# The first product of the second pair of K projections, moved between the first two score bursts

## What was changed

The token `a_x1` now stands ahead of `b_s1`, both of them parts of TensorE. `a_mx1` and `a_my1` are VectorE's and keep their order there. TensorE's order at this place goes from `b_s0, b_s1, a_x1, a_y1` to `b_s0, a_x1, b_s1, a_y1`. No instruction is added or taken away, and no wait is changed. `a_x1` of step 0 runs before the loop, so the order changes in 47 turns.

```diff
 SCHEDULE = """...
-    b_sub0 b_s0 a_rot1 b_nrm0 a_sqx0 a_mx1 b_s1 a_my1 a_x1 a_y1 c_xb a_sqy1 c_wo w_h0 b_s2 b_sum0 b_sub1
+    b_sub0 b_s0 a_rot1 b_nrm0 a_sqx0 a_mx1 a_my1 a_x1 b_s1 a_y1 c_xb a_sqy1 c_wo w_h0 b_s2 b_sum0 b_sub1 a_norm0
...
```

More of the change, by code:

```diff
@@ L57 @@
 SCHEDULE = """b_rcq a_mx0 a_xs+1 a_vs0 a_v0 a_v1 b_rq a_my0 a_x0 a_xh+1 b_scale0 a_rot0 a_vs1 a_y0 b_lnq b_max0 a_sqy0 b_rqt
-    b_sub0 b_s0 a_rot1 b_nrm0 a_sqx0 a_mx1 b_s1 a_my1 a_x1 a_y1 c_xb a_sqy1 c_wo w_h0 b_s2 b_sum0 b_sub1
[L59 to L63, removed]
+    b_sub0 b_s0 a_rot1 b_nrm0 a_sqx0 a_mx1 a_my1 a_x1 b_s1 a_y1 c_xb a_sqy1 c_wo w_h0 b_s2 b_sum0 b_sub1 a_norm0
+    a_xl+1 w_h1 a_sqx1 b_exp0 c_xs c_zl a_rck c_mu w_l0 b_s3 c_var b_nrm1 c_zsq a_halo a_x2 a_lnk a_rot2 c_rs
+    a_rot3 a_y2 a_rh a_sqy2 b_pt0 b_pto0 b_scale1 b_pt1 c_zh b_att0 w_l2 b_max1 a_rl b_att1 a_sp0 b_pto1 a_sqx2
+    c_h0 c_zn b_exp1 a_mx2 a_sp1 a_my2 b_oto0 c_gelu0 b_sum1 b_wo a_x3 c_wl c_gelu1 a_kn0 b_pto2 c_h1 b_pt2
+    c_hm0 a_y3 a_kn1 b_xb a_mx3 a_sqy3 a_sqx3 b_pt3 c_hm1 c_wh b_att2 c_h2 a_norm1 w_h2 a_my3 c_hm2 b_att3
+    b_pto3 c_down c_gelu2 c_fin w_l1 b_oto1""".split()
 LAG = {"w": 0, "a": 0, "b": 1, "c": 2}
```

## The program it belongs to

```python
def attn_layer(x, Wqkv, qs, ksc, Wo):
    qkv = x @ Wqkv
    q, k, v = jnp.split(qkv, 3, -1)              # 16 heads of 64 each
    q = l2norm(q) * qs
    k = l2norm(k) * ksc
    q = q * cos * scale + rotate_half(q) * sin * scale
    k = k * cos * inv + rotate_half(k) * sin * inv
    # each window of 32 queries sees its own 32 keys and the 32 before
    sim = jnp.einsum('bhwie,bhwje->bhwij', bq, bk2) * QK_SCALE
    sim = jnp.where(mask, -jnp.finfo(sim.dtype).max, sim)
    attn = jax.nn.softmax(sim, -1)
    out = jnp.einsum('bhwij,bhwje->bhwie', attn, bv2)
    return out @ Wo
for i in range(6):
    x = attn_layer(shift_tokens(x), ...) + x
    x = ffn_layer(shift_tokens(x), ...) + x
```

## Baseline

| what | before |
|---|---|
| median of 3 runs | 1740.15 us |
| the profiled execution's own time | 1741.58 us |
| its span | 1739.8 us |
| TensorE matmuls busy | 1576.3 us (91%) |
| TensorE weight loads busy | 1320.1 us (76%) |
| VectorE busy | 1237.9 us (71%) |
| ScalarE busy | 1150.9 us (66%) |
| GpSimd busy | 977.4 us (56%) |
| granted TensorE clock, mean | 0.976 |

### One profiled run, no edit

How to read it: one execution, slowest core, us unless ns; L and a number is a source line. 1 busy time by engine, 2 the same in 40 slices (tenths; PEclk the granted TensorE clock), 3 DMA queues, 4 the chain that set the end, 5 groups by cost and what they waited for, 6 DMA issues and landing times. The chain is left out here.

```text
span 1739.8 us, 75993 instructions
## 1 busy us (share of the span) xinstructions
PE 1576.3 (91%) x33938; PEld 1320.1 (76%) x33938; DVE 1237.9 (71%) x1958; ACT 1150.9 (66%) x2115; POOL 977.4 (56%) x709
## 2 busy tenths in 40 slices
PE   5979899989999989899998999999999999999987
PEld 4567787778778777777787787777777778778875
DVE  7676776767677677667776776776677677677762
ACT  2246677667767767576776677776767777767654
POOL 2155565756466656555674665575565576556541
PEclk9999999999999999999999999999999999999996
DMA  4265545545554556455446534545554554554440
GB/s 131 58 194 169 136 124 164 153 150 157 167 148 129 154 158 174 119 170 148 126 147 197 159 112 152 159 133 183 172 141 119 163 152 140 165 152 131 160 126 25
DMA packets 92422, 252.95 MB, mean 145 GB/s; under 512 B 23872, under 2 KB 30144, under 8 KB 91328
## 3 DMA queue, kind: packets, MB, share of 16 engines
q1 hardware_dynamic: 92096, 248.10, 48.3%
HBM read 44.59 MB, written 2.10 MB: 27 GB/s over the span
## 5 line engine op out<-in xcount | busy, mean ns | idle before, releaser
L789 DVE SCALAR_TENSOR_TENSOR UV<-ps,veca,rope 128x512 f32<-128x512 f32 x768 | 530.9, 743 | 173.0 <-PE ps L382 168.9
L1207 POOL TENSOR_TENSOR KK<-UV 128x512 f32<-128x512 f32 x192 | 241.4, 1278 | 406.4 <-DVE UV L789 403.3
L948 ACT ACTIVATE sq<-ps 128x512 f32<-128x512 f32 (+1 forms) x400 | 227.9, 583 | 274.2 <-PE ps L382 186.6
L1207 POOL TENSOR_TENSOR Qtb<-UV 128x512 f32<-128x512 f32 x192 | 242.9, 1286 | 67.7 <-DVE UV L789 67.7
L382 PEld LDWEIGHTS ps<-PT,V 64*64 64x64 f32 x12288 | 199.7, 136 | 87.3 <-ACT PT L948 58.1
L1212 POOL TENSOR_TENSOR E<-E,mx 128x1024 f32<-128x1024 f32 x96 | 190.7, 1986 | 125.4 <-DVE mx L862 125.4
L382 PE MATMUL ps<-PT,V 64*64 64x32 f32 x12288 | 221.1, 222 | 42.4 <-ACT PT L948 38.9
L382 PE MATMUL ps<-xh,wh 128*128 128x256 f32 x768 | 246.0, 320 | 11.9 <-issue 10.3
L1221 POOL TENSOR_TENSOR E<-E,ri 128x1024 f32<-128x1024 f32 x96 | 182.7, 1903 | 92.2 <-DVE ri L868 87.2
L382 PE MATMUL ps<-xl,wh 128*128 128x256 f32 x768 | 219.1, 285 | 4.9 <-issue 4.9
L382 PE MATMUL ps<-xh,wl 128*128 128x256 f32 x768 | 219.1, 285 | 0.9 <-issue 0.9
(11 more groups left out here) (123 smaller groups left out, 3050.4 us busy)
## 6 DMA issues: line engine op xcount, KB each, us to landing
V<-Vs SPq DMA_DIRECT2D x672, 128.0 KB
KK<-KK SPq DMA_DIRECT2D x192, 256.0 KB, 2.5
Qtb<-Qtb SPq DMA_DIRECT2D x192, 256.0 KB, 2.4
rope<-in_c_rope SPq DMA_DIRECT2D x48, 512.0 KB
raw<-in_Wqkv SPq DMA_DIRECT2D x6, 1536.0 KB, 6.7
V<-Vs SPq DMA_DIRECT2D x96, 64.0 KB
V<-V SPq DMA_DIRECT2D x96, 64.0 KB, 2.0
wo<-in_Wo SPq DMA_DIRECT2D x6, 512.0 KB, 4.5
```

Source lines behind the costliest of these rows:

```text
L789: e.scalar_tensor_tensor(UV[:, p % 2, slot, :].rearrange("p (i t) -> p i t", i=2), ps[:, half, :].rearrange("p (i t) -> p i t", i=2), veca ...
L948: return e.activation(out, in_, f, **kw)
L1207: e.tensor_tensor(dst, u, v, op).then_inc(s["rot_done"], 1)
```

## On the chip

The edit cost 2.0% of the run time.

The changed kernel took 1775.41 us, the median of 4 runs (1772.43 to 1777.94), against 1740.09 us (1736.7 to 1742.23, 4 runs) of the kernel before. The ratio is 1.0204, with a 95% interval of 1.0177 to 1.0231: slower by 35.3 us, where 1773 us was forecast. The interval has 2% inside, so the direction is clear, but not whether the loss is above 2%.

A forecast was written before the change was run, and what follows sets the result against it. TensorE was taken as nearly full but also waiting on the chain from the second score burst to the zs copy; about 40 x 0.9 = 36 us, less a little slack, on 1740.09 us gave 1773 us, range 1752 to 1788.

The forecast's parts named there:

- The main cause: Second score burst to VectorE's scaling, maximum, subtraction, exponential, zs copy: the moved product starts this chain about 0.9 us later.
- the earlier product buys nothing: Moved projection product on TensorE: its VectorE reader stands behind scaling and maximum, so having it earlier gains nothing.
- Where the wait shows: TensorE's product on zs waits for ScalarE's copy, 0.80 us in the turn, 37 times, 29.3 us in all.
- The delay of 0.9 us in a turn: VectorE's scaling after the second score burst starts about 0.9 us later, and so do the zs copy and its product.
- The hole: TensorE ahead of the moved product: about 0.2 us waiting for the square that ends at 819.62.
- the cost of parting the bursts: TensorE around the moved product: second burst ends at 821.13, or 821.2 with the change between kinds of tiles.
- About 40 turns that pay fully, the others partly: Turns of the loop: those that wait now count fully, the other 10 partly, about 40 x 0.9 = 36 us.
- later slack: Behind the delayed chain in the turns: takes up a little of the 36 us.

## Review

### Why the prediction was right, and where two of its terms were not

**The main cause is shown.** The moved product makes the second score burst end later; VectorE's scaling of the scores then starts 1.17 us later in the median turn, TensorE's product on zs 1.16 us later, and the median turn grows from 32.73 to 33.91 us. The proof is a kernel in which nothing is moved and the whole pair of bursts only waits for the square that the moved product waits for: its scaling comes 1.14 us later, its turn is 33.88 us, and it took 1769.91 us against the changed kernel's 1775.41, which is 31.6 us of loss against 35.3, each above the kernel before as run beside it. With half of the product between the bursts the scaling came 0.78 us later and the turn grew by 0.81; with only the wait between them, 0.35 and 0.35. Up to this size the turn pays the delay one for one.

**That the earlier product buys nothing: right.** Its reader on VectorE stands behind the scaling and the maximum, and starts only at 842.31 us in a turn where the product is done at about 839. When the reader was moved ahead of the scaling as well, the kernel took 1817.57 us: the squares came in time, but the scores waited for VectorE, and TensorE's waits for zs went from 34.4 to 91.2 us. That also shows which link binds there: the exponential and the copy into zs, and not the squares.

**Where the wait shows: only half right.** The forecast followed one wait, that of TensorE's product on zs for its copy. In the profile this wait grew only from 29.3 to 34.4 us, while the waits for squares, one place earlier in TensorE's order, went from 9.0 to 45.4 us. Both hang on the same late scaling, so the sum wasn't hurt, but a reader who had looked for the loss under the predicted name would have found a seventh of it.

**The delay of 0.9 us in a turn: too small, 1.16 measured.** The hole, in which TensorE waits for the square ahead of the moved product, held: forecast as 0.2 us, it is 0.23. What was under-sized is the cost of parting the bursts, 0.31 us in the turn that was read, of which the forecast had 0.07. The product takes 0.82 us and not 0.72, as its first matmul is followed after 0.22 us (838.11 to 838.33) and the others after 0.12; 0.09 us more pass between the slot of its last matmul (838.81 + 0.12) and the second burst at 839.02; and the bursts take 1.58 us together, but 0.84 and 0.86 us apart. The gap of 0.09 us stands at a change from 128x128 to 64x32 tiles. The Trainium skill says on the page TensorEngine Tiling (Array Packing), under Tiling Modes, Key Properties, that a change of tiling mode drains TensorE. The 0.09 us agree with that. The slow opening of a product is something else, or not that alone: in the kernel before it is 0.22 us too where the matmul ahead has 128x128 tiles as well, in 47 products like this one:

```profile
816.07 0.39 PE L382 MATMUL ps<-wl,xh 128*128 128x512 f32 x1
816.46 0.39 PE L382 MATMUL ps<-xh,wh 128*128 128x256 f32 x1
816.68 0.28 PE L382 MATMUL ps<-xh,wl 128*128 128x256 f32 x1
```

**About 40 turns that pay fully, the others partly: wrong.** I counted the turns that showed a wait for zs in the kernel before. In fact every undisturbed turn pays, that is every turn in which TensorE waits for semaphores alone and has its full clock; at the median of 1.18 us in 47 turns that is 55.5 us. Against it 19.2 us come back in the disturbed turns, where the forecast took off only a little for later slack. The stops of TensorE for which the profile shows no semaphore went from 42.8 to 20.4 us and the mean granted clock from 0.976 to 0.982. The errors nearly cancel: too small a delay in too few turns on one side, nearly nothing that comes back on the other. The forecast added 33 us, and 35.3 us came. The forecast time was that close by luck, though the path and the direction were right.

**What stays open.** Why the stops without a semaphore shrink. In the kernel before they come about every 68 us, every second turn, up to 1330 us, and hardly any later; 12 of its 24 stand inside the bursts of small matmuls. They fell in five of the kernels that delay the burst (to between 16.2 and 24.7 us), whether the bursts are parted or not, and less in the one with the output product ahead of both (36.0 us). In the four of those five whose delay is at most 1.17 us, 19 to 28 us come back in the profiled execution, 19 to 22 by the median times. How much of it is the stops and how much the clock wasn't separated. What the stops wait for can be read from the traces; it stands in the last part.

### What to carry to other kernels

In a kernel whose fullest engine also waits in every turn, ask of each burst which semaphore it signals, and who stands behind that signal: where the engines behind that signal are the last link of the turn, as here, work put ahead of it costs its whole length in each turn, even if it has to be done anyway and the engine does nothing extra. Moving a producer earlier was worth nothing here while its consumer's place in its own engine's order stayed the same; read the consumer's row first. And count the turns by measuring turn lengths from a fixed row, not by the number of waits of one name, since a delay moves the wait to the first consumer of the chain that comes.

### What the runs showed of the hardware that was not expected

A wait added to an undisturbed turn can leave the total unchanged. With a hole of about 0.33 us between the bursts in each turn the median turn grew from 32.73 to 33.08 us, and the kernel still took 1733.61 us against 1738.59, ratio 0.9973 (0.995 to 0.9995), while in the profiled executions the stops without a semaphore fell from 42.8 to 16.2 us and the mean granted clock rose from 0.976 to 0.988.

The stops without a semaphore end when instructions arrive. The traces list transfers of the kind "instruction" on DMA queue 8, 266 in each kernel, 16,384 bytes each and 6.3 to 6.7 us apart in the mean. Of all 131 such stops in the seven kernels, 129 end 1.15 to 1.75 us after one of these transfers has landed; by chance about one in eleven would. Here are a stop of the kernel before, its idle time in brackets, and a line of its view of the transfers from 376 to 379.5 us, where one on queue 8 lands at 378.1 us:

```profile
375.69 0.28 PE L382 MATMUL ps<-xl,wh 128*128 128x256 f32 x1
379.53 0.58 PE L382 MATMUL ps<-xh,wh 128*128 128x256 f32 x1 [3.57 <-issue]
...
q8 instruction: 1, 0.02, 1.7%
```

So TensorE stood for want of its next instructions, as far as a trace can show it. No run changed these transfers, and why some come late is open.

The lower clock often follows such a stop. In the kernel before, each of the ten turns with a granted clock below 1.00 has a stop of 1.6 us or more; in the changed kernel it is six of eight. One of these stops ends at 923.1 us, and the clock stands at 0.50 soon after, as the third number from the end of this row of its view by window tells. That is the level of 1.2 GHz, where 1.00 is 2.4 GHz:

```profile
925.00:928.00 3.00, 3.00 (x16) 3.00 (x16) 3.00 (x5) 1.24 (x3) 1.90 (x2) 0.50 0.00 0
```

The clock fell in more turns, and mostly without such a stop, in two of the kernels with a later burst. With 16 matmuls of the output product ahead of both bursts, turns with a granted clock of 1.00 took 34.35 us and turns with 0.95 took 35.4 to 35.6 us; the mean clock was 0.939, and the kernel 52 us slower than I had expected from the delay alone, some 33 us of it with the clock. In one of its turns TensorE waits 2.06 us for the square, until 1127.92 us, and 0.80 us for zs, until 1129.79 us, and from 1131 to 1133 us the granted clock is 0.50. The turn before it, with waits of 1.29 and 0.80 us at the same two places, keeps 1.00. The Trainium skill, TensorE: Matmul & The Clock Gate, Part 1, says that the gate is set by how busy TensorE has been recently and knows only these two levels. Both levels are in the traces. Over whole kernels the waits do not order the clocks: the mean is 0.939 here and 0.963 with the reader moved, but 0.982 with the changed kernel's waits, 0.988 with a wait alone between the bursts and 0.976 in the kernel before, which waits least for squares.
